# Routed slots of a mixture of experts: the second product in three rounded passes, operands split in every slot, ScalarE copying rows and results

**Profile.** How to read it: one execution, slowest core, us unless ns; L and a number is a source line. 1 busy time by engine, 2 the same in 40 slices (tenths; PEclk the granted TensorE clock), 3 DMA queues, 4 the chain that set the end, 5 groups by cost and what they waited for, 6 DMA issues and landing times. The chain is left out here.

```text
span 1052.8 us, 15007 instructions
## 1 busy us (share of the span) xinstructions
PE 915.0 (87%) x4445; PEld 722.2 (69%) x4447; DVE 707.4 (67%) x1225; ACT 493.8 (47%) x890; POOL 357.5 (34%) x323
## 2 busy tenths in 40 slices
PE   1258768889999999996899798598899999999998
PEld 1246647668787787884777677487767777777676
DVE  5968898756777767777552677588866455455466
ACT  5446633468888888885333465345422011011111
POOL 1130100057778787775000000314201222222174
PEclk9959889999999999998899899799899999999999
DMA  7210100042222121211000210302223677764387
GB/s 230 81 40 4 67 1 0 3 143 111 83 82 110 55 110 58 107 56 50 21 1 1 81 40 0 122 1 80 81 81 129 205 228 242 248 214 135 97 258 219
DMA packets 36728, 101.91 MB, mean 97 GB/s; under 512 B 5120, under 2 KB 5632, under 8 KB 34112
## 3 DMA queue, kind: packets, MB, share of 16 engines
q1 hardware_dynamic: 22880, 67.69, 18.5%
q0 software_dynamic: 6320, 20.71, 6.8%
q10 hardware_dynamic: 7488, 13.01, 3.3%
HBM read 80.56 MB, written 20.84 MB: 96 GB/s over the span
## 5 line engine op out<-in xcount | busy, mean ns | idle before, releaser
L840 POOL TENSOR_TENSOR expert_hid<-expert_prod,expert_gates 128x512 f32<-128x512 f32 x128 | 205.9, 1614 | 64.9 <-DVE expert_w_lo L894 32.5
L907 DVE TENSOR_TENSOR expert_prod<-up,expert_relu 128x512 f32<-128x512 f32 x128 | 88.4, 691 | 80.4 <-ACT expert_relu L870 72.4
L1821 POOL DMA_INDIRECT route_rows<-xn_scratch,slot_token x47 | 44.7, 951 | 185.8 <-PE turn L2210 135.9
L898 DVE TENSOR_TENSOR expert_hidp_lo<-expert_hid,expert_hidp_hi 128x512 fp32r<-128x512 f32 x128 | 101.6, 794 | 0.1
L1873 ACT ACTIVATE route_rows<-up 128x256 f32<-128x256 f32 x47 | 18.0, 384 | 169.2 <-PE up L2223 169.2
L865 ACT ACTIVATE expert_relu<-gate 128x512 f32<-128x512 f32 x128 | 76.2, 595 | 32.0 <-PE gate L61 30.6
L858 ACT ACTIVATE expert_hidp_hi<-expert_hid 128x512 fp32r<-128x512 f32 x128 | 80.5, 629 | 21.2 <-POOL expert_hid L840 18.2
L2233 PE MATMUL row<-w_ring,route_rows 128*128 x188 | 88.3, 593 | 0.0
L870 ACT ACTIVATE expert_relu<-expert_relu 128x512 f32<-128x512 f32 x128 | 79.5, 621 | 0.1
L2059 DVE COPY route_rows<-row 128x512 f32<-128x512 f32 x47 | 32.5, 692 | 42.1 <-PE row L2233 42.1
L59 PE MATMUL out<-xnt_hi,w_front_hi 128*128 128x512 f32 x96 | 42.4, 442 | 16.0 <-issue 14.5
(11 more groups left out here) (384 smaller groups left out, 2385.4 us busy)
## 6 DMA issues: line engine op xcount, KB each, us to landing
expert_gates<-gate_scratch SPq DMA_DIRECT2D x16, 1024.0 KB, 5.5
y_scratch<-route_rows ACTq DMA_DIRECT2D x47, 256.0 KB
w_ring<-in_wrt_up SPq DMA_DIRECT2D x16, 512.0 KB, 3.9
w_ring<-in_wrt_down SPq DMA_DIRECT2D x16, 512.0 KB, 5.6
expert_raw<-in_experts SPq DMA_DIRECT2D x16, 384.0 KB, 3.2
x_rows<-in_x SPq DMA_DIRECT2D x4, 1024.0 KB, 5.3
ctx_t<-in_ctx_t SPq DMA_DIRECT2D x4, 1024.0 KB, 5.0
ctx_raw<-in_ctx_t SPq DMA_DIRECT2D x4, 1024.0 KB, 4.8
```

The source lines that it names most:

```text
L840: pool.tensor_tensor(hid[:, m % 4], prod[:, m % 2], gates[:, i, g * GW:(g + 1) * GW], ALU.mult).then_inc(hid_ready, 1)
L898: dve.tensor_tensor(hidp[1][:, m % 4], hid[:, m % 4], whole(hidp[0][:, m % 4]), ALU.subtract).then_inc(hid_lo, 1)
L907: dve.tensor_tensor(prod[:, m % 2], up_bank[m % 2][:, :], relu2[:, m % 2], ALU.mult).then_inc(prod_ready, 1)
```

**Old kernel.**

| what | value |
|---|---|
| median of 3 executions | 1052.8 us (1052.72 to 1053.55) |
| the profiled execution, its time and its span | 1054.51 us, span 1052.8 us |
| PE, PEld, DVE, ACT, POOL busy, share of the span | 87%, 69%, 67%, 47%, 34% |
| PE busy in 870 to 890 us (routed slots), granted clock | 20.00 of 20.00 us, 1.00 |
| DVE busy in 870 to 890 us | 10.42 us |
| ACT busy in 870 to 890 us | 2.13 us |
| result copy on DVE at 879.64 us for 0.69 us, then the store's issue on ACT's queue | at 880.50 us, 0.34 us |

**Computes.**

```python
xt = x.reshape(B * S, H)                      # 2048 x 512
probs = softmax(xt @ W_router)                # 16 experts
top_v, top_i = top_k(probs, 2)
gate = sum(one_hot(top_i, 16) * top_v)
rt_mid = gelu(einsum('th,ehd->ted', xt, Wrt_up))            # 512 -> 256
routed_out = einsum('ted,edh->th', rt_mid * gate, Wrt_down) # 256 -> 512
```

**Modification.** The down product of a slot is done in three rounded passes. Its operands are split into a high part (rounded by ScalarE) and a low part (the rest, by VectorE): the hidden values, and the expert's down weights out of the ring, in every slot anew. ScalarE takes over the copies of the transposed rows and of the result rows from VectorE. The up product stays as it was. The new buffers take the place of others that are free in this stage.

```diff
--- before.py
+++ after.py
@@ -1712,11 +1712,12 @@
 
         w_ring = sb("w_ring", [P, RING, CU + CD])
         xt = [xn[1][:, i].rearrange("p (k t) -> p k t", k=KD) for i in range(2)]
-        mid_t = [xn[1][:, 2 + i, 0:HID].rearrange("p (j t) -> p j t", j=HJ) for i in range(2)]
+        mid_hi, mid_lo = mem.pair("slot_mid", [P, 2, HJ, P])
+        mid = wide[:, 0:2 * HJ * P // E1, :].rearrange("p s e -> p (s e)").rearrange("p (i j t) -> p i j t", i=2, j=HJ)
         rows, y = xn[0][:, 0:2], xn[0][:, 2:4]
 
-        w_slot = [hid[:, :, :].rearrange("p n t -> p (n t)"), sb("slot_w_up", [P, CU])[:, :]]
-        picks = kept.picks
+        w_slot = [hid[:, :, :].rearrange("p n t -> p (n t)"), xn[1][:, 2:4].rearrange("p n d -> p (n d)")]
+        picks, w_down_slot = kept.picks, kept.w_slot_down
 
         lane_hot = split.raw[:, 0:4, :].rearrange("p n m -> p (n m)").bitcast(BF16).rearrange("p (c j l) -> p c j l", c=2, j=NT)
         slot_ids = xn[0][:, :, :].rearrange("p n d -> p (n d)")[:, 0:2 * NT * SLOTS].bitcast(BF16).rearrange(
@@ -1739,7 +1740,9 @@
         w_loaded, w_ready = sem("rt_w_loaded"), sem("rt_w_ready")
         fetched = [sem("fetched_even"), sem("fetched_odd")]
         row_turned, xt_ready = sem("rows_turned"), sem("xt_ready")
-        slot_up, mid_t_ready = sem("up6_filled"), sem("mid_t_ready")
+        slot_up = sem("up6_filled")
+        mid_ready, mid_hi_ready, mid_lo_ready = sem("mid_ready"), sem("mid_hi_ready"), sem("mid_lo_ready")
+        w_down_hi, w_down_lo = sem("slot_w_down_hi"), sem("slot_w_down_lo")
         w_copied = sem("slot_w_copied")
         y_filled, y_ready = sem("y6_filled"), sem("y6_ready")
         y_stored = [sem("y_stored_even"), sem("y_stored_odd")]
@@ -1867,19 +1870,44 @@
                     wait_count(act, row_filled, g * GT)
                 act.activation(hidp[0][:, j], hid[:, j % 2], ACT.Copy).then_inc(hid_hi, 1)
 
+            def turned_rows(s, i):
+                act.wait_ge(row_turned, s + 1)
+                wait_count(act, slot_up, s - 1)
+                act.activation(xt[i][:, :, :].rearrange("p k t -> p (k t)"), turn_bank[i][:, :], ACT.Copy).then_inc(xt_ready, 1)
+
             def hidden(s, i):
                 act.wait_ge(slot_up, s + 1)
+                wait_count(act, mid_lo_ready, s - 1)
+                act.activation(mid[:, i], up_bank[i][:, 0:HID].rearrange("p (j t) -> p j t", j=HJ), ACT.Gelu
+                               ).then_inc(mid_ready, 1)
+                act.wait_ge(mid_ready, s + 1)
                 wait_count(act, y_filled, s - 1)
-                act.activation(mid_t[i][:, :, :].rearrange("p j t -> p (j t)"), up_bank[i][:, 0:HID], ACT.Gelu
-                               ).then_inc(mid_t_ready, 1)
-
-            def store(s, i):
+                act.activation(mid_hi[:, i], mid[:, i], ACT.Copy).then_inc(mid_hi_ready, 1)
+
+            def down_weights(s, i):
+
+                act.wait_ge(w_copied, s + 1)
+                place = act.value_load(slot_place[0:1, bass.ds(s, 1)], min_val=0, max_val=RING - 1)
+                wait_count(act, y_filled, s - 1)
+                act.activation(w_down_slot[i][0][:, :, :].rearrange("p j d -> p (j d)"),
+                               w_ring[:, bass.ds(place, 1), CU:CU + CD].rearrange("p o m -> p (o m)"), ACT.Copy
+                               ).then_inc(w_down_hi, 1)
+
+            def result_and_store(s, i):
+                act.wait_ge(y_filled, s + 1)
+                stored = (s - i) * 8
+                wait_count(act, y_stored[i], stored)
+                act.activation(y[:, i, :], row_bank[i][:, :], ACT.Copy).then_inc(y_ready, 1)
                 act.wait_ge(y_ready, s + 1)
                 act.dma_start(kept.y_dram[bass.ds(s * P, P), :], y[:, i, :]).then_inc(y_stored[i], 16)
 
-            def hidden_and_store(s, i):
+            def slot(s, i, more=True):
+                if more:
+                    turned_rows(s + 1, 1 - i)
                 hidden(s, i)
-                store(s - 1, 1 - i)
+                result_and_store(s - 1, 1 - i)
+                if more:
+                    down_weights(s + 1, 1 - i)
 
             high_x(0)
             normed_x(2)
@@ -1894,14 +1922,18 @@
                 for j in range(NH):
                     gelu(g, j)
 
+            down_weights(0, 0)
+            turned_rows(0, 0)
+            turned_rows(1, 1)
             hidden(0, 0)
-            hidden_and_store(1, 1)
+            down_weights(1, 1)
+            slot(1, 1)
             with act.Fori(1, SLOTS // 2) as pair:
                 s = 2 * pair
-                hidden_and_store(s, 0)
-                hidden_and_store(s + 1, 1)
-            hidden_and_store(SLOTS - 1, 0)
-            store(SLOTS - 1, 0)
+                slot(s, 0)
+                slot(s + 1, 1)
+            slot(SLOTS - 1, 0, more=False)
+            result_and_store(SLOTS - 1, 0)
             act.wait_ge(shifted, 2)
             act.activation(flat(probs[:, :, :]), flat(logits[:, :, :]), ACT.Exp).then_inc(exped, 1)
             act.activation(flat(route_gate[:, :, :]), flat(route_gate[:, :, :]), ACT.Exp).then_inc(exped, 1)
@@ -2036,12 +2068,6 @@
                 step.tick(dve.tensor_copy(slot_limit[:, :], slot_end[:, :]))
                 step.tick(dve.scalar_tensor_tensor(route_row[:, :, :], first[:, :, :], float(P), lane[:, :, :], ALU.mult, ALU.add))
 
-            def turned_rows(s, i):
-                up_weights(s, i)
-                dve.wait_ge(row_turned, s + 1)
-                wait_count(dve, slot_up, s - 1)
-                dve.tensor_copy(xt[i][:, :, :].rearrange("p k t -> p (k t)"), turn_bank[i][:, :]).then_inc(xt_ready, 1)
-
             def up_weights(s, i):
 
                 e = dve.value_load(slot_expert[0:1, bass.ds(s, 1)], min_val=0, max_val=E1 - 1)
@@ -2051,12 +2077,24 @@
                 dve.tensor_copy(w_slot[i], w_ring[:, bass.ds(place, 1), 0:CU].rearrange("p o m -> p (o m)")
                                 ).then_inc(w_copied, 1)
 
-            def result(s, i):
-                dve.wait_ge(y_filled, s + 1)
-
-                stored = (s - i) * 8
-                wait_count(dve, y_stored[i], stored)
-                dve.tensor_copy(y[:, i, :], row_bank[i][:, :]).then_inc(y_ready, 1)
+            def low_weights(s, i):
+                place = dve.value_load(slot_place[0:1, bass.ds(s, 1)], min_val=0, max_val=RING - 1)
+                dve.wait_ge(w_down_hi, s + 1)
+                hi, lo = w_down_slot[i]
+                dve.tensor_tensor(lo[:, :, :].rearrange("p j d -> p (j d)"),
+                                  w_ring[:, bass.ds(place, 1), CU:CU + CD].rearrange("p o m -> p (o m)"),
+                                  whole(hi[:, :, :]).rearrange("p j d -> p (j d)"), ALU.subtract).then_inc(w_down_lo, 1)
+
+            def low_hidden(s, i):
+                dve.wait_ge(mid_hi_ready, s + 1)
+                dve.tensor_tensor(mid_lo[:, i], mid[:, i], whole(mid_hi[:, i]), ALU.subtract).then_inc(mid_lo_ready, 1)
+
+            def slot(s, i, more=2):
+                low_hidden(s, i)
+                if more > 1:
+                    up_weights(s + 2, i)
+                if more > 0:
+                    low_weights(s + 1, 1 - i)
 
             def combine(tiles):
                 for j in tiles:
@@ -2105,22 +2143,17 @@
             split_hidden(1, range(NH))
             shift()
             add_rows(1, (0,))
-            turned_rows(0, 0)
+            up_weights(0, 0)
             add_rows(1, (1,))
-            turned_rows(1, 1)
-            turned_rows(2, 0)
-            result(0, 0)
-            turned_rows(3, 1)
-            result(1, 1)
-            with dve.Fori(1, SLOTS // 2 - 1) as pair:
+            up_weights(1, 1)
+            low_weights(0, 0)
+            slot(0, 0)
+            with dve.Fori(1, SLOTS // 2) as pair:
                 s = 2 * pair
-                turned_rows(s + 2, 0)
-                result(s, 0)
-                turned_rows(s + 3, 1)
-                result(s + 1, 1)
-            turned_rows(SLOTS - 1, 0)
-            for s in range(SLOTS - 3, SLOTS):
-                result(s, s % 2)
+                slot(s - 1, 1)
+                slot(s, 0)
+            slot(SLOTS - 2, 1, more=1)
+            slot(SLOTS - 1, 0, more=0)
 
             add_rows(1, (2, 3))
             weigh()
@@ -2215,7 +2248,7 @@
                 pe.wait_ge(w_copied, s + 1)
                 if isinstance(s, int) and s < 2:
                     pe.wait_ge(gelu_ready, 2 * NH - 1 + s)
-                wait_count(pe, mid_t_ready, s - 1)
+                wait_count(pe, mid_ready, s - 1)
 
                 for j in range(HJ):
                     for k in range(KD):
@@ -2224,25 +2257,23 @@
                                          start=(k == 0), stop=(k == KD - 1))
                 done.then_inc(slot_up, 1)
 
-            def down(s, i, place):
-                pe.wait_ge(mid_t_ready, s + 1)
+            def down(s, i):
+                pe.wait_ge(w_down_lo, s + 1)
```

(16 more changed lines are left out.)

**After the run.** The kernel now needs 0.64% more time.

| kernel | median | lowest to highest | ratio, 95% interval |
|---|---|---|---|
| before (9 runs beside it) | 1053.07 us | 1051.54 to 1053.83 | 1 |
| after (9 runs) | 1059.91 us | 1055.61 to 1063.58 | 1.0064 (1.0048 to 1.0081) |

The account below looks back on a forecast made before the run. The prediction took the bound of the routed slots to move from TensorE to ScalarE: (4.38 - 3.95) x 46 slots, about +20 us on 1052.8, stage start and end nearly unchanged. It expected 1072 us, between 1060 and 1086.

Parts of the forecast that it names:

- the bound moves from TensorE to ScalarE: Routed slots: TensorE falls from 3.95 to 3.62 us, ScalarE needs 4.3 to 4.45 and sets the pace; slower 0.89.
- the sum for ScalarE's work in one slot: Routed slots: 3.07 us of activations plus store wait, store issue, register load and loop, 4.3 to 4.45 us.
- the end of the stage: Start and end of the routed stage, around the slots: claimed nearly unchanged by the change.
- weights rounded, rows copied, GELU, hidden values rounded: ScalarE per slot: 1.06 us for down weights, 0.61 for turned rows, 0.38 for GELU, 0.41 for rounding its result.
- result copy up to the store's issue: ScalarE per slot: 0.61 us to copy the result rows, then about 0.17 for the store's wait, hidden behind nothing.
- store's issue and register load, up to the next activation: ScalarE per slot: store issue about 0.4 us, register load of the ring place 0.5 to 0.6, hidden behind nothing.
- the end of the loop's body: ScalarE in the routed slots: 0.15 us for the loop, added to its slot.
- VectorE about 4.05 us in a slot: Routed slots: low hidden part 0.42, copy 0.69, subtraction 1.22, loads and loop 1.6 to 1.75; exceeds 3.62 and 3.95.
- 1.6 to 1.75 us for its loads and loop: VectorE per slot: register loads and loop, from its idle time before the weight copy, 1.23 us for two loads and loop end.
- The six passes: TensorE's second product per slot: six rounded passes take 1.4 us instead of 1.72, so its slot falls to 3.62.
- the register load of the ring's place: ScalarE per slot: one load of the ring place takes 0.5 to 0.6 us and hides behind nothing.
- the other side: If loads and store issue overlap, ScalarE 3.1, VectorE 2.5 us, TensorE stays bound: 1052.8 - 47 x 0.32, about 1038; faster 0.07.

**Why the prediction was right in direction and wrong in size.**

**What happened.** ScalarE became the bound of the routed slots (a slot is the work on 128 gathered rows). In the changed kernel a slot takes 4.03 us, and ScalarE fills all of it: five activations, the issue of a store and one register load, with no wait for another engine. TensorE alone would need 3.62 us with the three rounded passes instead of its 3.94 before, but it has to wait. From the third to the sixth slot the transposes still come 3.62 us apart; from the eighth on, with ScalarE fallen behind, it is about 4.03. Two runs show it from both sides. With 0.53 us less for VectorE in a slot (its subtraction cut to half the columns) the kernel took 1059.3 us, as the change did; with 0.43 us less for ScalarE (its rounding cut to half) it took 1040.8 us. The kernel before took 1053.6 us beside them. So the gain of the passes, 13 us, is real and was more than spent: 13.1 us under the kernel before with both engines relieved, 6.8 us above it as the change stands.

**The direction.** The prediction said that the bound moves from TensorE to ScalarE and that the kernel gets slower. It does, by a factor of 1.0064 (1.0048 to 1.0081). The two copies that moved to ScalarE are not what did it by themselves: put on ScalarE in the kernel before, they left it at 1052.7 us, ratio 0.9996 (0.9982 to 1.0010). Whether the rounding of the weights would have done it without them no run shows. The one that gave the result copy back to VectorE took 1088.6 us, because ScalarE then had to wait in order for VectorE's copy before it could issue the store. That the direction came out right is in part luck: the slot grew by only 0.09 us, and the terms below were off by up to 0.3 us each.

**The size: the step that failed.** It is the sum for ScalarE's work in one slot. The prediction gave it 4.38 us and took from it (4.38 - 3.95) x 46, about 20 us, so 1072 us and no less than 1060. Measured were 4.03 us and 1059.9 us. The answer is a small difference of two large terms: an error of 0.35 us in 4.38, 8%, turned 3.7 us for the slots into 20. The whole effect came out about three times too large, and no worse only because 2.2 us at the end of the stage, which the prediction left out, made up for some of it. The terms, each from one start to the next:

| term | predicted | measured |
|---|---|---|
| weights rounded, rows copied, GELU, hidden values rounded | 1.06 + 0.61 + 0.38 + 0.41 = 2.46 us | 0.97 + 0.47 + 0.41 + 0.32 = 2.17 us |
| result copy up to the store's issue | 0.61 + 0.17 = 0.78 us | 0.75 us |
| store's issue and register load, up to the next activation | 0.4 + 0.55 = 0.95 us | 1.11 us |
| the end of the loop's body | 0.15 us | none seen: 1.28 and 1.29 us idle in either slot of the pair |
| sum | 4.34 us (4.38 was used) | 4.03 us |

The prediction's stated 4.3 to 4.45 us do not follow from its own terms, which add up to 4.29 to 4.39.

The largest error is the first: durations were added where the records overlap. The turned rows' copy is recorded with 0.58 us, but the GELU starts 0.47 us after it; the weights' rounding has 1.06 us, and its successor starts after 0.97. The Trainium skill, "Perfetto Trace Analysis", section "Optimizing Scalar/DVE Operations", says of the data-access overhead of each instruction that the profile shows about twice the time for which the engine is busy with it, because the half that acknowledges the write overlaps with the next instruction. The trace agrees that the records overlap, by 0.09 and 0.11 us for these two activations. The trace of before had it too, in two copies of VectorE 0.61 us apart with 0.69 us recorded:

```profile
881.33 0.69 DVE L2051 COPY slot_w_up<-w_ring 128x1024 f32 x1 [1.00 <-issue]
881.94 0.68 DVE L2043 COPY route_rows<-turn 128x512 f32<-128x512 f32 x1
```

The second error is the loop's end, 0.15 us, taken over from VectorE's idle time before. On ScalarE the body ends with the longest activation, and both slots of a pair are equally long; that the end of the body hides behind this activation is a likely reading, which no run tested. An error the other way took back about as much: the store's issue and the register load together were put 0.16 us too low.

**VectorE: wrong.** The prediction gave VectorE about 4.05 us in a slot (its terms add up to 3.93 to 4.08), over TensorE's 3.62. With ScalarE relieved and VectorE's work whole, the slot was 3.62 us. So VectorE needs no more than that. The 1.6 to 1.75 us for its loads and loop were added in full; that they lie partly behind running work is the likely reading (in that run its idle time ahead of the weight copy was 0.41 us in one slot and 1.21 us in the next), but no run took one of them away.

**TensorE and the register load: right.** The six passes were put at 1.4 us and TensorE's slot at 3.62. With the register load of the ring's place taken away from ScalarE and every activation kept, the slots came 3.62 us apart, the kernel took 1042.5 us, and the idle time ahead of the rounding fell from 1.28 to 0.61 us. The load thus costs ScalarE 0.67 us in a slot, where 0.5 to 0.6 was said. That term alone, 47 times, decides whether the change is slower or faster. The Trainium skill, "DMA: Bandwidth & Descriptors", section "Latency and other measured facts", names a floor of about 600 ns for a `tensor_load`. The trace agrees only if the load is taken with the register operations behind it, 0.67 us; the record TENSOR_LOAD itself has a median of 0.29 us. Not right was the prediction's reading of the other side, in which every load and the issue would have to overlap: one of them gone is enough to make TensorE the bound. The 15 us that this side was worth by the prediction (47 x 0.32) came out as 13.1.

**The end of the stage: left out.** The prediction held the start and the end unchanged. From the last transposes to the last store the kernel before took 9.8 us and the changed one 12.0 us. In the last slot rounding (1.06 us), subtraction (1.23), product and copy follow one another with nothing to hide behind, but that is not what costs: without ScalarE's register load, and with all of this kept, the end took 10.0 us. So 2.0 of the 2.2 us are ScalarE's pace again, in the slots that it has still to finish. Together with the 3.7 us before the last transposes this makes 5.9 us of the 6.8. The rest, 0.9 us, is within the spread of the runs and not explained.

**What stays open.** The changed kernel's nine times spread over 8 us, the four of the variant with half of VectorE's subtraction, which has the same pace, over 4.0, and those of the three variants at TensorE's pace, four runs each, over 1.2 to 2.1 us; no run looked into that. Nor did one measure VectorE's own limit, or the rounding with the copies left on VectorE at a better place in its order.

**What to carry to other kernels.**

When a change takes time off the engine that sets the pace and gives work to the others, add up for each of them the whole chain of one round, with the sequencer's work between its instructions (store issue, register load), and compare that with the new pace to see which engine sets it, and with the old one to see what it costs. Take the terms from one start to the next in a trace of back-to-back instructions, not from their durations. Where the sum lands close to the pace, look at the register loads first: one of 0.67 us in a chain of 4.03 us was enough here to turn a gain of 1.0% into a loss of 0.6%. And before a step is handed to another engine, look at who waits for it in order: with the result copy handed back to VectorE, ScalarE had less work and the kernel took 1088.6 us.

**What the hardware showed that was not expected.**

The gather of GpSimd, 951 ns on average before, took 1533 ns after the change, though it is the same instruction. What sets its length is whether VectorE's subtraction of the weights, an operation with two inputs in SBUF, is already running when the gather starts. In the changed kernel:

```profile
875.73 1.23 DVE L2084 TENSOR_TENSOR slot_w_down_lo<-w_ring,slot_w_down_hi 128x1024 fp32r<-128x1024 f32 x1 [0.94 <-ACT slot_w_down_hi L1892]
...
875.91 1.86 POOL L1824 DMA_INDIRECT route_rows<-xn_scratch,slot_token  x1 [2.55 <-PE turn L2243]
```

With the result copy on VectorE the order of the two is the other way round in most slots:

```profile
877.54 0.95 POOL L1824 DMA_INDIRECT route_rows<-xn_scratch,slot_token  x1 [3.77 <-PE turn L2248]
...
877.61 1.23 DVE L2080 TENSOR_TENSOR slot_w_down_lo<-w_ring,slot_w_down_hi 128x1024 fp32r<-128x1024 f32 x1 [0.99 <-ACT slot_w_down_hi L1892]
```

In the first pair 1.05 us of the subtraction are left when the gather starts, and the gather is 0.92 us longer than the 0.94 us of one that runs alone. Over the traces of all kernels here, 96 gathers start during such a subtraction. All but two of them are longer than 0.94 us by what is left of it less 0.08 to 0.13 us, and not longer where less than that is left. Where the gather starts first, by 0.06 to 0.17 us in 40 slots, it takes 0.94 to 0.95 us, and the subtraction its usual 1.22 to 1.23. So it is the order of the starts that counts and not the length of the subtraction as such: with the full subtraction, the gather took 966 to 1016 ns on average in the runs without ScalarE's register load, with the result copy on VectorE and with half of ScalarE's rounding, and 1066 ns with half of the subtraction and the slots as long as after the change.

It cost next to nothing: in the changed kernel the transposes' weight loads waited for gathered rows for 1.9 us in all, where before they waited for 3.1. That the gather waits for the subtraction to end is read from these times; no run changed only the order. The Trainium skill, "SBUF — State Buffer", section "SBUF: two separate sides", tells of an exclusive lock on a port pair of the two engines, for such operations only against one of GpSimd that reads SBUF. That section has whichever of the two comes second blocked. For a gather that comes second the traces agree. For a subtraction that comes second they do not, as it is not held up. Whether the gather takes that lock, no run here shows.
